# Attention scores from two-part fp32r operands on two row tiles of TensorE, maxima turned by transfers

### What does this kernel compute?

```python
# B=4, S=2048, D=256, DH=128 features a branch, H=8 heads of DK=16
def mha(xin, wq, bq, wk, bk, wv, bv, wo, bo):
    q = (xin @ wq.T + bq).reshape(b, s, H, DK)
    k = (xin @ wk.T + bk).reshape(b, s, H, DK)
    v = (xin @ wv.T + bv).reshape(b, s, H, DK)
    scores = jnp.einsum('bshd,bthd->bhst', q, k) * (1.0 / np.sqrt(DK))
    a = jax.nn.softmax(scores, axis=-1)
    o = jnp.einsum('bhst,bthd->bshd', a, v).reshape(b, s, DH)
    return o @ wo.T + bo
x1 = layernorm(xh + mha(xh, ...1), g1, be1)
x2 = layernorm(xsh + mha(xsh, ...2), g2, be2)      # xsh = holt(x)
```

### What does the change do?

Queries and keys are split in two fp32r parts instead of three bf16 parts, and three products of parts (hi*hi, hi*lo, lo*hi) are stacked on 48 partitions. The keys' first half lies on partitions 0 to 47 and the second half on 64 to 111, the queries on both. A maximum matmul of a step reads the other half than the score matmul of the same step. Two maximum tiles go to a pair of banks, and one reduction takes 128 x 1024. The maxima go to the rows by transfers (two to turn them, one to copy them to the second half) from queries taken with a stride of four as weights. LEAD is 32 steps instead of 24. The levels of the second branch are made partly in the loop, in half banks; banks are shared in two rings (three for ACT, two pairs for DVE). Some tensors of SBUF are overlaid, and loads and stacking transfers move between queues.

```diff
-RING = 3
 SCORES = 3
+PAIRS = 2
+HALVES = 2
+KEYS = S // HALVES
+HALF_TILES = NT // HALVES
 MAX_JOBS = TC * NCH
-LEAD = MAX_JOBS + 8
-ROWS_LAG = 6
+LEAD = 2 * MAX_JOBS
 WEIGH_LAG = 3
-Q_PART = (0, 0, 1, 0, 1, 2)
-K_PART = (0, 1, 0, 2, 1, 0)
+Q_PART = (0, 0, 1)
+K_PART = (0, 1, 0)
 ROWS = DK * len(Q_PART)
+SIDE = 64
-QK_ORDER = [("k", c) for c in range(NCH)] + [("q", c) for c in range(OCH)]
-EARLY_LEVELS = 3
+QK_ORDER = [("k", 2), ("k", 3), ("q", 0), ("q", 1), ("k", 0), ("k", 1)]
+V_TILES = 2 * TC
...
+    halves = [("levels", i, half) for i in range(NCH + OCH) for half in range(2)]
+    early, late = halves[:4], halves[4:]
+    for i, job in enumerate(late):
+        at[i // 2, 4 + 8 * (i % 2)] = job
...
-        ks = sb("k_rows", [128, H, S], BF16)
-        qs = sb("q_rows", [128, H, OWN], BF16)
+        ks = sb("k_rows", [128, H, KEYS], F32R)
+        qs = sb("q_rows", [128, H, OWN], F32R)
...
+            def load_rows(n):
+
+                _, c, h = unit_of(n)
+
+                sp.wait_ge(max_split, n + 1)
+                for r in range(2):
+                    sp.dma_start(qs[ROWS + r:ROWS + r + 1, h, c * C:(c + 1) * C].bitcast(F32), mcol[n % 2][:, r, :].bitcast(F32)
+                                 ).then_inc(rows_turned[n % 2], 16)
+
+                sp.wait_ge(rows_turned[n % 2], 16 * 2 * (n // 2 + 1))
+                sp.dma_start(qs[SIDE + ROWS:SIDE + ROWS + 2, h, c * C:(c + 1) * C].bitcast(F32),
+                             qs[ROWS:ROWS + 2, h, c * C:(c + 1) * C].bitcast(F32)).then_inc(rows_loaded[n % 2], 16)
+
+            for h in range(3):
+                first_keys(h)
+            for n in range(UNITS_A):
+                load_rows(n)
+                if n + 3 < H:
+                    first_keys(n + 3)
+                h = n - OCH * H + H - 2
+                if 0 <= h < H:
+
+                    sp.wait_ge(parts_ready, 2 * QK_CHUNKS)
+
+                    sp.wait_ge(act_full, ACT_AT["score", step_of(n - 2, NT - 1)] + 1)
+                    for half in (1, 0):
+                        stack_keys(sp, h, half)
+                    stack_queries(sp, h, stacked[h])
...
-                bank = ring_bank(("max", m))
-                q0 = c * C + t * T
-                nc.tensor.matmul(bank[:, :], qs[0:ROWS, h, q0:q0 + T], ks[0:ROWS, h, kc * C:(kc + 1) * C],
-                                 start=True, stop=True).then_inc(ring_full, 1)
+                if kc == 0:
+                    banks = dve_banks(("max", m // 2))
+                banks = p_dve[DVE_AT["max", m // 2] % PAIRS]
+                row = SIDE * half
+                every_tc = qs[row:row + ROWS, h, c * C:(c + 1) * C].rearrange("r (p t) -> r t p", t=TC)[:, t, :]
+                done = nc.tensor.matmul(banks[:, kc, :], every_tc,
+                                        ks[row:row + ROWS, h, kc * C:(kc + 1) * C], start=True, stop=True)
+                if kc:
+                    done.then_inc(dve_full, 1)
...
-                nc.tensor.matmul(p_score[s % SCORES][:, :], ks[0:ROWS + 2, h, k * T:(k + 1) * T],
-                                 qs[0:ROWS + 2, h, c * C:(c + 1) * C], start=True, stop=True).then_inc(scored, 1)
+                    pe.wait_ge(rows_loaded[n % 2], 16 * (n // 2 + 1))
+                row, key = SIDE * (k // HALF_TILES), k % HALF_TILES * T
+                nc.tensor.matmul(bank[:, :], ks[row:row + ROWS + 2, h, key:key + T],
+                                 qs[row:row + ROWS + 2, h, c * C:(c + 1) * C], start=True, stop=True).then_inc(act_full, 1)
...
-                nc.vector.reduce_max(mpart[n % 2][:, t, kc:kc + 1], full(("max", m))[:, :], AX.X).then_inc(ring_read, 1)
+                if m % 2 == 0:
+                    return
+                n, j = m // MAX_JOBS, m % MAX_JOBS
+                half, t = 1 - j // HALF_TILES, j % HALF_TILES // 2
+                pair = full(("max", m // 2))[:, :, :].rearrange("p a c -> p (a c)")
+                nc.vector.reduce_max(mpart[n % 2][:, t, half:half + 1], pair, AX.X).then_inc(dve_read, 1)
```

More of the change, by code:

```diff
@@ L53, in unit_of, with step_of @@
     return n // (OCH * H), n // H % OCH, n % H
+def step_of(n, k):
+    return n * NT + k
 def attention_plan():
-    ring, side, run_in, steps = {}, {}, [], []
+    act_at, dve_at, run_in, steps = {}, {}, [], []
     total = UNITS_A * MAX_JOBS
-    for t in range(0, NT, TC):
-        ring["v", 0, t] = len(ring)
+    for t in range(0, NT, V_TILES):
+        dve_at["v", 0, t] = len(dve_at)
     at = {}
@@ L68, in attention_plan @@
             at[n, 11], at[n, 13] = ("o_feat", branch, c), ("project", branch, c)
+    halves = [("levels", i, half) for i in range(NCH + OCH) for half in range(2)]
+    early, late = halves[:4], halves[4:]
+    for i, job in enumerate(late):
+        at[i // 2, 4 + 8 * (i % 2)] = job
     for i in range(QK_CHUNKS):
[L70 to L74, removed]
+        at[5 + i, 1] = ("qk", 1, i)
+    for i in range(NT // V_TILES):
+        at[6 + 3 * i, 13] = ("v", 1, i * V_TILES)
+    at[UNITS_A - 1, 8] = ("y_turn",)
     def block(m, into):
         if m < total:
-            ring["max", m] = len(ring)
+            if m % 2 == 0:
+                dve_at["max", m // 2] = len(dve_at)
             into.append(("max", m))
[L80 to L87, removed]
+        if 0 <= m - 1 < total and (m - 1) % MAX_JOBS == MAX_JOBS - 1:
+            into.append(("split", (m - 1) // MAX_JOBS))
     for m in range(LEAD):
         block(m, run_in)
-        level, half = EARLY_LEVELS + m // 6, m // 3 % 2
-        if m % 3 == 2 and level < NCH + OCH:
-            run_in.append(("levels", level, half))
+        if m % 8 == 7:
+            job = early[m // 8]
+            act_at[job] = len(act_at)
+            run_in.append(job)
     for n in range(UNITS_A):
@@ L96, in attention_plan @@
             jobs = []
+            act_at["score", step_of(n, k)] = len(act_at)
             block(LEAD + n * NT + k, jobs)
@@ L99, in attention_plan @@
                 job = at[n, k]
-                kind = side if job[0] in ("o_sum", "o_feat", "qk") else ring
+                kind = act_at if job[0] in ("o_sum", "o_feat", "qk", "levels") else dve_at
                 kind[job] = len(kind)
@@ L103, in attention_plan, with attention @@
             steps.append((n, k, jobs))
-    return ring, side, run_in, steps
-def attention(nc, a, shared, handed):
+    return act_at, dve_at, run_in, steps
+def attention(nc, a, shared, handed, early):
     zz, ff_hi_lo, yT, aff, ident, sel, wo = (shared[k] for k in ("z", "ff", "yT", "affine", "ident", "quad_sum", "wo"))
     o_raw, o_tok, o_sum, o_feat = (handed[k] for k in ("o_raw", "o_tok", "o_sum", "o_feat"))
-    RING_AT, SIDE_AT, RUN_IN, PLAN = attention_plan()
+    xT, w, hx, lstate, lin, lout, carry, first, states = (
+        early[k] for k in ("x_feat", "w_qkv", "x_half", "holt_state", "holt_lin", "holt_lout", "holt_carry", "holt_first",
+                           "holt_states"))
+    ACT_AT, DVE_AT, RUN_IN, PLAN = attention_plan()
     with ExitStack() as ctx:
@@ L129, in attention @@
         bo = sb("b_o", [T, BRANCHES, DH])
[L130 to L133, removed]
+        qk_f = sb("qk_f", [DH, C])
+        mpart = [sb(f"max_part{i}", [T, TC, HALVES]) for i in range(2)]
         mneg = sb("max_neg", [T, TC])
-        mcol = [sb(f"max_hi_lo{i}", [T, TC, 2], BF16) for i in range(2)]
+        mcol = [sb(f"max_hi_lo{i}", [T, 2, TC], F32R) for i in range(2)]
         o_rec = sb("o_rec", [T, TC, BATCH])
         prob = [sb(f"prob{i}", [T, QUAD, C]) for i in range(2)]
[L139 to L145, removed]
         FF_STAGE = 512
@@ L180, in attention, with stack_keys, stack_queries @@
         part_of = {"q": q_part, "k": k_part}
[L182 to L187, removed]
+        def stack_keys(queue, h, half):
+            for j, part in enumerate(K_PART):
+                row = SIDE * half + j * DK
+                queue.dma_start(ks[row:row + DK, h, :].bitcast(F32),
+                                k_part[part][h * DK:(h + 1) * DK, half * KEYS:(half + 1) * KEYS].bitcast(F32)
+                                ).then_inc(stacked[h], 16)
+        def stack_queries(queue, h, done):
+            for half in (1, 0):
+                for j, part in enumerate(Q_PART):
+                    row = SIDE * half + j * DK
+                    queue.dma_start(qs[row:row + DK, h, :].bitcast(F32), q_part[part][h * DK:(h + 1) * DK, :].bitcast(F32)
+                                    ).then_inc(done, 16)
         def wait_stacked(engine, h, branches):
-            engine.wait_ge(stacked[h], 16 * (STACK * branches - (0 if h else SOFT)))
-            if h == 0:
-                engine.wait_ge(stacked_soft, 16 * SOFT)
+            engine.wait_ge(stacked[h], 16 * STACK * (1 if branches == 1 else 3))
+            engine.wait_ge(first_queries[h], 16 * STACK)
         @block.sync
@@ L204, in _ @@
                 sp.dma_start(dst, src).then_inc(holt_loaded, 16)
[L205 to L220, removed]
@@ new lines, in first_keys @@
```

(109 more changed lines are left out.)

307 lines of the change are left out of this document (128 added, 179 removed).

### Where does the old version spend its time?

The page is one execution under the profiler, slowest core; times in us unless marked ns, Lnnn a source line. Parts: engine busy times, 40 slices in busy tenths (PEclk is TensorE's granted clock), DMA queues, the critical chain, the costliest instruction groups (busy, mean ns, idle before and its releaser), DMA issues. The chain is left out here.

```text
span 729.6 us, 10352 instructions; the slowest of 8 cores (712.8 to 729.6 us)
## 1 busy us (share of the span) xinstructions
PE 683.8 (94%) x3778; PEld 356.3 (49%) x3778; DVE 516.0 (71%) x975; ACT 414.9 (57%) x771; POOL 176.1 (24%) x153
## 2 busy tenths in 40 slices
PE   5799999999999999999999999996988799999995
PEld 3565233333333333323333323265776688788884
DVE  3335888787788888888887888847869565855454
ACT  4000678777778787787887777853643223222221
POOL 4731650211110000000000000046574452323320
PEclk9755799999999999999999999998979999999998
DMA  8543510000032222000000000057000321213210
GB/s 213 86 79 73 145 49 1 0 2 1 1 63 51 49 48 53 2 1 1 1 1 1 0 1 1 1 157 262 1 1 0 103 59 45 59 58 101 59 44 29
DMA packets 18714, 34.73 MB, mean 48 GB/s; under 512 B 4646, under 2 KB 6984, under 8 KB 18632
## 3 DMA queue, kind: packets, MB, share of 16 engines
q1 hardware_dynamic: 17176, 29.89, 17.0%
q0 software_dynamic: 1488, 4.19, 2.2%
HBM read 23.51 MB, written 1.11 MB: 34 GB/s over the span
## 5 line engine op out<-in xcount | busy, mean ns | idle before, releaser
L536 DVE TENSOR_REDUCE max_part<-p_ring 128x1 f32<-128x512 f32 x512 | 324.3, 684 | 78.3 <-PE p_ring L268 77.9
L517 ACT ACTIVATE prob<-p_score 128x512 f32<-128x512 f32 x512 | 271.5, 601 | 74.5 <-PE p_score L290 73.7
L268 PE MATMUL p_ring<-k_rows,q_rows 96*128 96x512 bf16 x512 | 200.5, 397 | 0.0
L290 PE MATMUL p_score<-q_rows,k_rows 98*128 98x512 bf16 x512 | 195.8, 385 | 0.7 <-ACT prob L517 0.6
L306 PE MATMUL p_av<-prob,v_ones 128*32 128x512 f32 x1024 | 137.3, 608 | 0.7 <-ACT prob L517 0.7
L268 PEld LDWEIGHTS p_ring<-k_rows,q_rows 96*128 96x128 bf16 x512 | 50.1, 99 | 161.1 <-DVE max_part L536 116.8
L1323 DVE TENSOR_TENSOR act_lo<-gated,act_hi 128x512 fp32r<-128x512 f32 x52 | 53.4, 1029 | 60.6 <-ACT act_hi L1212 60.3
L1227 ACT ACTIVATE gated<-p_unit 128x512 f32<-128x512 f32 x36 | 21.6, 599 | 103.7 <-PE p_unit L1020 85.2
L290 PEld LDWEIGHTS p_score<-q_rows,k_rows 98*128 98x128 bf16 x512 | 50.3, 99 | 53.2 <-ACT prob L517 18.3
L763 POOL TENSOR_TENSOR z_scale<-z_var_eps,z_power 128x8 f32<-128x8 f32 x1 | 1.7, 1671 | 263.2 <-DVE z_var_eps L629 263.2
L1018 PE MATMUL p_unit<-h_feat,w_experts_high 128*128 128x512 f32 x144 | 57.7, 401 | 6.1 <-DVE gated L1315 6.1
(11 more groups left out here) (203 smaller groups left out, 811.1 us busy)
## 6 DMA issues: line engine op xcount, KB each, us to landing
cw_all<-cw_kept SPq DMA_DIRECT2D x32, 256.0 KB, 3.2
w_raw<-in_experts SPq DMA_DIRECT2D x18, 384.0 KB, 13.1
k_rows<-k_part SPq DMA_DIRECT2D x96, 64.0 KB, 2.4
q_rows<-q_part SPq DMA_DIRECT2D x93, 32.0 KB, 2.0
ff_raw<-in_ff POOLq DMA_DIRECT2D x8, 256.0 KB, 3.4
x_feat<-in_x_feat SPq DMA_DIRECT2D x4, 256.0 KB, 6.9
x_in<-in_x_own SPq DMA_DIRECT2D x2, 512.0 KB, 5.8
z_tok<-in_x_half POOLq DMA_DIRECT2D x1, 512.0 KB, 12.6
```

The source lines that it names most:

```text
L268: nc.tensor.matmul(bank[:, :], qs[0:ROWS, h, q0:q0 + T], ks[0:ROWS, h, kc * C:(kc + 1) * C], start=True, stop=True).then_inc(ring_full, 1)
L290: nc.tensor.matmul(p_score[s % SCORES][:, :], ks[0:ROWS + 2, h, k * T:(k + 1) * T], qs[0:ROWS + 2, h, c * C:(c + 1) * C], start=True, stop ...
L517: nc.scalar.activation(prob[k // QUAD % 2][:, k % QUAD, :], p_score[s % SCORES][:, :], ACT.Exp, scale=1.0 / DK ** 0.5).then_inc(exped, 1)
L536: nc.vector.reduce_max(mpart[n % 2][:, t, kc:kc + 1], full(("max", m))[:, :], AX.X).then_inc(ring_read, 1)
```

### What were the times without the change?

| | before |
|---|---|
| median of 2 runs | 733.5 us (732.82 to 734.18) |
| profiled execution, time | 731.37 us |
| profiled execution, span | 729.6 us |
| busy: PE, PEld, DVE, ACT, POOL | 94%, 49%, 71%, 57%, 24% |
| chain that ended last: PE, DVE, issue, DMA | 17%, 9%, 3%, 2% |
| score and maximum matmuls | 512 each |
| exponentials (128 x 512), mean | 512, 601 ns |
| reductions (128 x 512), mean | 512, 684 ns |

### What was predicted before the run?

The prediction took PE's chain to pace attention before the change and DVE after it, at 2.6 us a group. 733 - 45 (attention) - 23 (run-in) gave about 665 us; it predicted 662, 8 in 10 between 630 and 700.

### What happened to the run time?

The edit cost 3.2% of the run time.

The changed kernel is slower: 764.73 us median of 11 runs (751.77 to 769.74) against 732.59 us for the kernel before (10 runs), 4.4% more. Runs in which some cores stand out as late are called slow and are left out of the ratio, which is 1.0321 with a 95% interval of 1.0259 to 1.0384; the profiled run is one of these late ones, with core 1 some 20 us behind the middle core. I had forecast 662 us.

A forecast was written before the change was run, and what follows sets the result against it.

The forecast's parts named there:

- the 128 groups, and 25 us for projections and levels: Attention stage: 128 groups at 2.6 us, 335 us, plus about 25: 360 us instead of 405, 45 us less.
- PE needs 2.0 us a group, then DVE is the limit: Attention group: row halves side by side leave PE about 2.0 us; DVE's reductions, splits and waits set 2.6 us.
- the rows of maxima leave PE and ACT: Attention stage: transfers replace the rows' work on PE and ACT; ACT then needs about 2.3 us a group.
- three small transfers a unit: Rows of maxima in attention: transfers take some 5 us behind a lead of 16 steps (10 us), so hidden.
- the first maximum near 30 us, the first score near 50: Run-in before attention: two-part splits and levels moved into the loop start it earlier, 23 us less.
- the expert stage, 250 us, stays: Expert stage after attention: unchanged at 250 us.
- The slow case that I had priced: Attention: halves run serially, exposed strided loads add 0.1 us per matmul; 108 us more, about 800; slower overall had 0.04.

### Why was the prediction wrong?

The forecast was 662 us, 70 us faster; the kernel took 764.7 us in the median against 732.6, and 3.2% more by the ratio on record (2.6 to 3.8%).

The main cause is work moved into the loop while TensorE is at half clock. Eight half-levels of the second branch (fp32 matmuls, each making half of a chunk of smoothed levels) had been made ahead of the first score, and came to stand among the first sixteen groups of four steps. On the profiled core the first fifteen groups took 87.0 us; the kernel before took 47.0 us for them. These 40 us are more than the whole 38.3 us by which the two profiled spans differ; the rest nearly cancels. That core was the latest of the eight: on the middle core the fifteen groups took 71.1 us instead of 46.2, while the first score came only 14 us earlier.

With all levels put back ahead of the loop and nothing else changed, the fifteen groups took 45.1 us on the middle core and 52.9 on the slowest, the first score came 22 us later, and the kernel took 747.1 us instead of 764.7. Of these 17.6 us, 7 are found on the middle core and in the ratios to the kernel before; the others lie in the cores whose clock comes back late. So the levels explain a part of the loss. Two further causes were shown, each by a kernel of its own on top of that one: the place of the rows' transfers in SP's order (11.7 us), and the strided weight loads (14.5 us).

The 87.0 us are made of two parts, worked out from the starts of the weighings. A plain group at half clock takes 4.31 us, at full clock 2.75; fifteen of them at half clock are 64.7 us, and seven groups with a half-level, 7.50 us instead of 4.31, add 22.3 us. Against fifteen plain groups at full clock, 41 us, the clock cost some 23 us and the levels 22. Core 1 had half clock until about 158 us, core 2 until about 100, in the same execution; the kernel before had it back by about 85 us on every core. The slowest core sets the time, so a clock that comes back late on one core is paid in full.

Point by point:

- Forecast: the 128 groups, and 25 us for projections and levels, so that the stage from the first score to the expert stage takes 360 us instead of 405. This is the step that failed. The stage took 456.3 us on the profiled core, which is 128 groups of 2.75 us (352 us) and 104 us more. Of these 104 us, 46 lie in the first fifteen groups, 10 in the two groups that waited for rows of maxima, 42 in the other groups that carry projections and sums, and the rest at the ends of the stage. The forecast had a hint at hand: the stage before, 405 us, less its own 128 groups, 365 us, leaves 40 us, and that stage had no levels in it. I counted 25 us with the levels added, and took the 23 us by which they shorten the run-in as a gain all the same.
- Forecast: PE needs 2.0 us a group, then DVE is the limit, and a group takes 2.6 us. A group took 2.75 us, so of the 0.25 us that I took off the 2.85 us before, 0.10 came. That the two matmuls start together was right (10 ns apart at the head of a group). The Trainium skill, TensorE: Matmul & The Clock Gate, Part 3, says that matmuls on different row groups run concurrently, started within 4 ns of each other; the trace agrees roughly, with 10 ns. But the eight matmuls and the waits between them still filled 1.76 us where they had filled 1.85. The weight load of each maximum matmul took 317 ns for a tile that takes every fourth query, against 99 ns for the bf16 load before. I had named this price only for a case in which the halves don't run side by side. With contiguous query tiles, in the kernel with early levels, the load took 206 ns, the group 2.61 us and the kernel 732.6 us instead of 747.1. DVE was not the limit either: the last groups, beside which no maxima are made or reduced any more, mostly still take 2.60 us. So a pace of 2.6 us is there without DVE, for another reason than the one I gave; that the numbers agree is chance.
- Forecast: the rows of maxima leave PE and ACT. That held: every fourth group fell from 3.26 to 2.74 us. But another group of each unit took 2.94 us where it was 2.85, and the groups with output sums and projections grew, from 3.95 to 4.36 and from 3.31 to 3.95 us, which I put down, untested, to more changes between row tiles and the full array. Full-array filler matmuls placed between 64-row ones showed 0.42 us for such a change and the way back, at half clock.
- Forecast: three small transfers a unit, some 5 us behind a lead of 10, hidden. Right for almost every unit, wrong for one. In unit 11 the rows stood behind twelve stacking transfers in SP's order, and PE idled 8.3 us; two groups took 15.8 us instead of 5.7. With the stacking one unit later, in the kernel with early levels, they took 5.7 us and the kernel 735.4 us instead of 747.1.
- Forecast: the first maximum near 30 us, the first score near 50, 23 us less than before. The first maximum came at 29.5 us, the first score at 60.4, 13.3 us less than before, and between 55.7 and 61.3 us on all cores; 32 maxima at half clock and four half-levels took 31 us and not 20. What was gained there was the moved levels: with all of them back in the run-in the first score came at 80.7 us on the middle core, 8 us later than in the kernel before.
- Forecast: the expert stage, 250 us, stays. It took 251.2.
- The slow case that I had priced, both halves one after the other with exposed loads, 3.7 us a group and about 800 us in all, did not occur. Its own terms, 733 + 108 - 23, give 818 us. With maximum and score matmul on the same half, groups in which they really followed one another took 3.43 us.

The two changes on top of the kernel with early levels, taken together off its 747.1 us, would bring 720.9 us, below the kernel before; that is arithmetic, the two were not run together, and the contiguous tiles leave the maxima with the wrong queries.

What stays open: what exactly holds a group at 2.60 us once maxima and reductions are gone. In those groups PE waits for ACT and ACT for PE, which suggests a loop: weighing, first score behind it, its exponential, the score that reuses its bank, the weighing again. The one run that was meant to break it, with the weighing one score later, split the pairs of maxima and slowed the group to 3.49 us, so it says nothing on this. Nor was it shown what brings the clock back: only that with the fp32 levels out of the loop it was back for good at 88 to 116 us instead of 116 to 159, and that full-array fillers did not bring it back before 93 us.

### What carries over to other kernels?

Before counting a faster inner step, look at the granted clock where the loop begins, and count everything moved into that stretch at its price there (here 3.19 us for a half-level, and 4.31 us instead of 2.75 for a plain group), on the core where the clock comes back last. Compare the forecast's remainder with that of the kernel before: it should not shrink when work is added to the stage. When two matmuls are to run side by side, cost their weight loads first: here the load's form was worth 14.5 us. Look also for a stretch of the trace where the work to be sped up is absent: its pace shows how far the speed-up can go. And when a small transfer joins a queue whose issuer also waits for other things, follow the issuer's whole order once, at the busiest unit.

### What did the runs show of the hardware?

- A weight load of 48 x 128 fp32r values took 317 ns with a stride of four values and 206 ns contiguous (mean of 512 each); 96 x 128 bf16 values took 99 ns. The stride cost half as much again.
- Going from 64-row tiles to the full array and back added 0.42 us to a pair of matmuls at half clock, an exposed weight load of 0.30 us included.
- A maximum matmul and a score matmul on different halves of the rows started 10 ns apart. With the same-half order, where maxima and scores followed one another, the group took 3.43 us instead of 2.94.
- In one execution of one kernel, the half clock lasted until about 100 us on one core and until 158 us on another, at the same work; PE of the later core was busy for all but 0.04 us from 60 to 160 us. A core can also return and fall back: core 0 of the changed kernel read 1.00 from 90 to 100 us and 0.50 from 120 to 140 us.
